# Attention masks cast by ScalarE from one constant, and a new order of all engines in a two-layer attention kernel on eight cores

**Trace summary.** The page is one execution under the profiler, slowest core; times in us unless marked ns, Lnnn a source line. Parts: engine busy times, 40 slices in busy tenths (PEclk is TensorE's granted clock), DMA queues, the critical chain, the costliest instruction groups (busy, mean ns, idle before and its releaser), DMA issues.

```text
span 334.1 us, 6676 instructions; the slowest of 8 cores (330.8 to 334.1 us)
## 1 busy us (share of the span) xinstructions
PE 294.1 (88%) x1602; PEld 187.7 (56%) x1602; DVE 235.2 (70%) x426; ACT 155.9 (47%) x307; POOL 154.6 (46%) x219
## 2 busy tenths in 40 slices
PE   4639999989999999989899987888999999999950
PEld 4538887758686775755565462553444545454340
DVE  5474797768999689759466746957778879764153
ACT  2324333421353036353352355546576675776912
POOL 7774449547467779999979933100000000000014
PEclk9996999999999999999999999959999999999995
DMA  5936778440610072413200022043200000000002
GB/s 127 283 82 159 174 171 207 116 94 2 144 49 1 14 177 64 105 25 73 57 0 3 4 72 57 8 97 89 64 2 2 4 0 1 3 2 3 0 0 63
DMA packets 15259, 21.68 MB, mean 65 GB/s; under 512 B 3244, under 2 KB 6764, under 8 KB 15224
## 3 DMA queue, kind: packets, MB, share of 16 engines
q1 hardware_dynamic: 15224, 21.27, 26.6%
HBM read 3.81 MB, written 0.52 MB: 13 GB/s over the span
## 4 chain that ended last, share of the span: by engine, by line
PE 62%; DVE 9%; issue 8%; SPq 7%; POOL 6%; DMA 4%; ACT 3%; DVEq 0%; POOLq 0%; ACTq 0%
PE ring L966 9%; PE ring L1073 8%; PE attn L982 8%; SPq L850 6%; PE ring L1010 6%; PE attn L956 5%; PE ring L1022 5%; PE ring L936 4%; PE ring L937 3%; PE ring L1044 2%; DMA x<-x_dram 2%; PE ring L999 2%; PE ring L1055 2%; PE ring L1026 2%; POOL probs L1262 2%
## 5 line engine op out<-in xcount | busy, mean ns | idle before, releaser
L1132 ACT ACTIVATE probs<-ring 128x512 f32<-128x512 f32 (+1 forms) x208 | 107.6, 589 | 75.6 <-PE ring L966 26.5
L1513 DVE TENSOR_REDUCE mx<-ring 128x1 fp32r<-128x512 f32 x128 | 79.7, 682 | 29.1 <-PE ring L1073 28.9
L1262 POOL TENSOR_TENSOR probs<-probs 128x256 f32<-128x256 f32 (+2 forms) x64 | 58.2, 925 | 12.9 <-ACT probs L1132 9.6
L1301 POOL TENSOR_SCALAR var<-moments 128x4 f32<-128x4 f32 x10 | 2.3, 234 | 127.5 <-DVE moments L1397 127.1
L1458 DVE TENSOR_REDUCE mx<-ring 128x1 f32<-128x512 f32 x64 | 33.6, 579 | 6.2 <-PE ring L1022 6.1
L1280 POOL TENSOR_TENSOR rqk<-rtmp 128x256 f32<-128x256 f32 x32 | 26.0, 821 | 22.8 <-DVE rtmp L1435 20.6
L982 PE MATMUL attn<-probs,v 128*32 128x512 f32 x256 | 34.1, 604 | 2.3 <-ACT probs L1132 2.3
L956 PE MATMUL attn<-probs,v 128*64 128x512 f32 (+3 forms) x192 | 34.9, 495 | 0.0
L1473 DVE RECIPROCAL ot<-ring 128x256 f32<-128x256 f32 x16 | 27.3, 1735 | 7.5 <-PE ring L1037 7.4
L1435 DVE TENSOR_TENSOR rtmp<-ring,rope 128x512 f32<-128x512 f32 x32 | 21.8, 686 | 11.0 <-PE ring L1010 9.8
L936 PE MATMUL ring<-steps,k 128*128 128x512 f32 (+2 forms) x64 | 23.7, 370 | 0.1
(11 more groups left out here) (133 smaller groups left out, 545.9 us busy)
## 6 DMA issues: line engine op xcount, KB each, us to landing
steps<-hilo SPq DMA_DIRECT2D x24, 256.0 KB, 3.4
steps<-hilo SPq DMA_DIRECT2D x24, 128.0 KB, 3.4
k<-hilo SPq DMA_DIRECT2D x8, 256.0 KB, 3.8
steps<-hilo SPq DMA_DIRECT2D x32, 64.0 KB, 2.0
rope<-rope_in_dram SPq DMA_DIRECT2D x2, 512.0 KB, 8.9
k<-hilo SPq DMA_DIRECT2D x8, 128.0 KB, 3.4
k<-hilo SPq DMA_DIRECT2D x16, 64.0 KB, 2.0
qs<-hilo SPq DMA_DIRECT2D x16, 64.0 KB, 2.0
```

The costliest lines, as they stand in the source:

```text
L1132: nc.scalar.activation(probs[:, SLOT_OF[u], c0:c1], bank_of(item)[:, c0:c1], ACT.Exp, scale=SCALE1 if item[0] == "unit1" else SCALE2).then ...
L1262: add(a[:, q0:], a[:, q0:], probs[:, SLOT_OF[u], c0:c0 + HALF - q0], ALU.add).then_inc(sum_done, 1)
L1513: last = V.tensor_reduce(mx2[:, a, b, HT * h + qb:HT * h + qb + 1], m[:, :], AX_X, ALU.max)
```

**Old kernel.**

| what | value |
|---|---|
| median of 3 runs | 336.41 us (335.49 to 336.88) |
| profiled execution, its own time | 336.91 us |
| its span (slowest core, core 6) | 334.1 us |
| spans of the 8 cores | 330.8 to 334.1 us |
| TensorE matmuls (PE) busy | 294.1 us, 88% |
| VectorE (DVE) busy | 235.2 us, 70% |
| ScalarE (ACT) busy | 155.9 us, 47% |
| GpSimd (POOL) busy | 154.6 us, 46% |

**Task.**

```python
x = x + _layernorm(attn(_layernorm(x), Wq, Wk, Wv, Wo))     # 8 heads of 64, RoPE
x = x + _layernorm(ffn(_layernorm(x), router_prob, ...))    # routed second attention, 8 heads of 16

# the first one, per head
scores = einsum('bhqd,bhkd->bhqk', rope(q), rope(k)) * scale
scores = where(tril(ones(t, t)), scores, -inf)              # causal mask
probs = softmax(scores)
```

**Patch.** The masks: VectorE's four instructions (two casts and two that build `qmask`) are dropped. ScalarE makes two casts in their place. `qmask` is gone; for the maxima the matmul now takes the mask block as its stationary operand and the padded identity `ipad` as the moving one, which gives the transposed mask. The number of matmuls is the same. TensorE waits for ScalarE's count in place of VectorE's.

The order: durations in the table are set anew (most are longer), `PULL` holds new numbers for all groups, `SLACK` goes from 0.91 to 1.84 and `STAY` from 484.1 to 474.2. `max2` now depends in the table on the clearing of its keys too, and `split` on ScalarE waits for the later of both rotated quarters in any order.

```diff
-    "masks": "V", "consts": "G", "blank": "G", "mark1": "S",
+    "masks": "A", "consts": "G", "blank": "G", "mark1": "S",
...
-    "recip": (1.72,), "scale": (0.61,), "oproj": (3.6,), "x1": (0.61,),
-    "xnT": (0.44, 0.68), "proj2": (0.9, 1.1, 0.75, 5.0), "v2p": (0.9, 0.61), "max2": (0.23, 0.6),
+    "recip": (1.72,), "scale": (0.61,), "oproj": (3.6,), "x1": (0.8,),
+    "xnT": (0.44, 0.68), "proj2": (0.9, 1.25, 0.65, 5.0), "v2p": (0.9, 0.61), "max2": (0.23, 0.6),
...
-    (("stats", "x", 0), "V"): 4.9, (("stats", "x", 1), "V"): 7.9, (("y0T", 0), "P"): 6.0, (("wsplit", 0), "A"): 7.4,
-    (("wsplit", 1), "A"): 13.2, (("wsplit", 4), "A"): 13.9, (("masks",), "V"): 14.1, (("rot", 0, "k", 0), "V"): 11.2,
+    (("stats", "x", 0), "V"): 5.2, (("stats", "x", 1), "V"): 8.5, (("y0T", 0), "P"): 6.0, (("wsplit", 0), "A"): 7.8,
+    (("wsplit", 1), "A"): 13.6, (("wsplit", 4), "A"): 14.3, (("masks",), "A"): 15.0, (("rot", 0, "k", 0), "V"): 11.2,
...
-        return 1.4 if engine == "V" else 2.3 if item[1] == "y" else 1.75
+        return 1.35 if engine == "V" else 3.0 if item[1] == "y" else 2.0
...
-        return 0.8 if engine == "A" else 1.05
+        return 0.8 if engine == "A" else 1.4
...
-        return {"P": own, "A": 0.06 + (c1 - c0) / 1200, "G": 0.95 if len(groups) == 2 else 1.24}[engine]
+        return {"P": own, "A": 0.06 + (c1 - c0) / 1200, "G": 1.25}[engine]
...
-            out["P"] += [(("proj2", a, "q", h // 4), "S"), (("proj2", b, "k", h // 4), "S")]
+            out["P"] += [(("proj2", a, "q", h // 4), "S"), (("proj2", b, "k", h // 4), "S"), (("clear", "k", b), "S")]
...
-SLACK, RESERVED, STAY = 0.91, 0, 484.1
+SLACK, RESERVED, STAY = 1.84, 0, 474.2
...
-        qmask = sb("qmask", [P, 3 * P], F32R)
-        identr = sb("identr", [P, P], F32R)
+        ipad = sb("ipad", [P, 3 * P], F32R)
+        identr = ipad[:, P:2 * P]
...
-                        pe.wait_ge(vec_done, after("vec_done", ("masks",)))
+                        pe.wait_ge(evac_done, after("evac_done", ("masks",)))
...
-                        last = mm(m[:, multiplied - 2 * P:multiplied], identr[:], qmask[:, at:at + 2 * P],
+                        last = mm(m[:, multiplied - 2 * P:multiplied], kmask[:, P:2 * P], ipad[:, at:at + 2 * P],
                                   start=False, stop=True, skip_group_check=True)
...
-                act.wait_ge(rope_done, after("rope_done", ("rot", n, w, 1)))
+                act.wait_ge(rope_done, after_all("rope_done", [("rot", n, w, x) for x in range(2)]))
...
+                if k == "masks":
+                    act.wait_ge(mask_loaded, 16)
+                    act.wait_ge(ident_loaded, 16)
+                    act.wait_ge(masks_zeroed, 2)
+                    nc.scalar.copy(identr, ident[:])
+                    nc.scalar.copy(kmask[:, P:2 * P], mask32[:]).then_inc(evac_done, 1)
...
-                if k == "masks":
-                    dve.wait_ge(mask_loaded, 16)
-                    dve.wait_ge(ident_loaded, 16)
-                    dve.wait_ge(masks_zeroed, 2)
-                    V.tensor_copy(identr[:], ident[:])
-                    V.tensor_copy(kmask[:, P:2 * P], mask32[:]).then_inc(link, 1)
-                    ch.wait()
-                    V.tensor_scalar(mask32[:], mask32[:], -1.0, MASKED, ALU.mult, ALU.add).then_inc(link, 1)
-                    ch.wait()
-                    last = V.scalar_tensor_tensor(out=qmask[:, P:2 * P], in0=ident[:], scalar=-MASKED, in1=mask32[:],
-                                                  op0=ALU.mult, op1=ALU.add)
```

More of the change, by code:

```diff
@@ L205 @@
     "split": (0.53, 0.65), "stack": (2.75,), "unit2": (0.23, 0.49), "pv2": (0.9,), "sum1": (0.95,),
-    "recip": (1.72,), "scale": (0.61,), "oproj": (3.6,), "x1": (0.61,),
-    "xnT": (0.44, 0.68), "proj2": (0.9, 1.1, 0.75, 5.0), "v2p": (0.9, 0.61), "max2": (0.23, 0.6),
+    "recip": (1.72,), "scale": (0.61,), "oproj": (3.6,), "x1": (0.8,),
+    "xnT": (0.44, 0.68), "proj2": (0.9, 1.25, 0.65, 5.0), "v2p": (0.9, 0.61), "max2": (0.23, 0.6),
     "top2": (0.22, 0.17, 0.5), "oev": (0.49,), "wts": (0.6, 0.2), "o2T": (0.44, 1.1), "aoT": (0.44, 0.49),
-    "resid": (1.6, 0.8), "fproj": (0.9, 0.47), "add": (0.65,), "store": (0.5,), "clear": (4.3, 0.5), "masks": (1.0,),
+    "resid": (1.6, 0.8), "fproj": (0.9, 0.47), "add": (0.65,), "store": (0.5,), "clear": (4.3, 0.5), "masks": (0.5,),
     "consts": (1.3,), "blank": (1.8,), "mark1": (0.5,),
@@ L249, in time_of @@
     if k == "norm":
-        return 0.8 if engine == "A" else 1.05
+        return 0.8 if engine == "A" else 1.4
     if k == "normp":
-        return 0.75
+        return 0.88
     if k == "o2T" and engine == "V":
-        return 1.8 if item[3] else 0.36
+        return 1.95 if item[3] else 0.4
     if k == "unit1":
@@ L354, in needs @@
             if item[1] == 0:
-                out["P"].append((("masks",), "V"))
+                out["P"].append((("masks",), "A"))
         if k == "max2":
             _, a, b, h, _ = item
-            out["P"] += [(("proj2", a, "q", h // 4), "S"), (("proj2", b, "k", h // 4), "S")]
+            out["P"] += [(("proj2", a, "q", h // 4), "S"), (("proj2", b, "k", h // 4), "S"), (("clear", "k", b), "S")]
         if k == "top1" and item[1] >= 2:
@@ L534 @@
 PE_JOBS = ACT_FREES + DVE_FREES
-ACT_DOES = tuple(k for k in ACT_FREES if k != "oproj") + ("y0T", "wsplit", "split", "oev", "wts", "norm", "resid")
+ACT_DOES = tuple(k for k in ACT_FREES if k != "oproj") + ("y0T", "wsplit", "split", "oev", "wts", "norm", "resid", "masks")
 POOL_TILES = ("normp", "resid")
-DVE_DOES = tuple(k for k in DVE_FREES if k != "sum1") + ("stats", "split", "recip", "scale", "x1", "proj2", "wts", "add", "masks")
+DVE_DOES = tuple(k for k in DVE_FREES if k != "sum1") + ("stats", "split", "recip", "scale", "x1", "proj2", "wts", "add")
 DVE_FREE_RUNNING = ("recip", "max1", "max2", "rot", "split", "proj2", "top1")
-LINKS = {"stats": 1, "wts": 1, "masks": 2}
+LINKS = {"stats": 1, "wts": 1}
 def increments(item):
@@ L577 @@
 PULL = {
-    "V 0": -9.2, "V 1": 5.1, "V 2": -7.2, "V 3": 16.9, "V 4": -35.8, "V 5": -67.1, "V 6": 8.3, "V 7": -8.8,
-    "add 0": -21.6, "add 1": 20.4, "aoT 0": -1.4, "aoT 1": -1.9, "blank": -2.7, "clear k": -36.0, "consts": -17.7,
[27 rows of a table removed]
+    "V 0": 5.4, "V 1": 61.5, "V 2": 12.7, "V 4": -0.9, "V 5": 18.8, "V 7": -18.6, "add 0": -3.1, "add 1": -13.5,
+    "aoT 0": 1.6, "aoT 1": 1.0, "blank": -11.4, "clear k": 26.8, "clear q": 6.2, "consts": -6.6, "fproj 0": -0.7,
[26 rows of a table added]
 }
-SLACK, RESERVED, STAY = 0.91, 0, 484.1
+SLACK, RESERVED, STAY = 1.84, 0, 474.2
 def takes_bank(item):
@@ L939, in unit1 @@
                         at = c0 - (q0 - m0)
-                        last = mm(s[:, at:at + 2 * P], identr[:], kmask[:, P - (q0 - m0):3 * P - (q0 - m0)],
+                        last = mm(s[:, at:at + 2 * P], identr, kmask[:, P - (q0 - m0):3 * P - (q0 - m0)],
                                   start=False, stop=True, skip_group_check=True)
@@ L1156, in job @@
                     wsplit(item)
+                    return
+                if k == "masks":
[4 more added lines that the diff above has]
+                    nc.scalar.copy(kmask[:, P:2 * P], mask32[:]).then_inc(evac_done, 1)
                     return
@@ L1559, in _ @@
             V.memset(kmask[:].bitcast(F32), 0.0).then_inc(masks_zeroed, 1)
-            V.memset(qmask[:].bitcast(F32), 0.0).then_inc(masks_zeroed, 1)
+            V.memset(ipad[:].bitcast(F32), 0.0).then_inc(masks_zeroed, 1)
             for item in ORDER["V"]:
```

**Predicted.** Except at its ends the kernel was taken as bound by TensorE, busy 294.1 of 334.1 us, so only idle and lower-clock time could be won: 336.4 - 3 - 1 - 0.5 = 331.9 us, range 327.0 to 337.5.

**After the run.** The kernel now needs 0.56% less time.

| | before | after |
|---|---|---|
| median of 10 runs | 336.57 us (335.49 to 337.35) | 334.37 us (334.12 to 335.75) |
| ratio to before, 95% interval | | 0.9944 (0.9930 to 0.9957) |
| span, slowest core | 334.1 us | 332.3 us |
| span, mean of the 8 cores | 332.5 us | 330.3 us |
| idle time of TensorE (PE), mean of the cores | 38.7 us | 34.6 us |

The kernel became faster by 2.2 us between the medians (by the ratio 0.56%, or 1.9 us), where 4.5 us were forecast; the time lies in the range. In some executions of a kernel, whatever the kernel, the cores of one half of the chip, or of both, show a lower clock throughout and the time is longer; these stand in the medians but not in the ratios, nor in the mean spans over executions given further down. The page of the kernel after, its slowest core (core 4): busy time, and the clock of TensorE in tenths over 40 slices of the span.

A forecast was written before the change was run, and what follows sets the result against it.

The forecast's parts named there:

- The masks' term: At the start: without VectorE's four mask instructions (3.18 us), TensorE starts at about 21.3 and not 24.44 us: -3 us.
- The clock's term: Behind TensorE's gap at the start: lower clock loses about 3.1 us of full-speed work; a third counted as saved, -1 us.
- The step that failed: New order, acting everywhere: at most 3.7 us to be had between 216 and 224 us; -0.5 us counted, nothing for tail.
- the rival: Middle: new TensorE wait, about 3 us idle plus 3.1 us lost work, ending at 339.5 us; chance of slower 0.15.

**Why the prediction was right on the masks and wrong on the sum.**

The forecast was 331.9 us: 3 us by taking VectorE's four mask instructions out of the start, 1 us of clock behind it, 0.5 us by the new order. Measured were 334.37 against 336.57 us, ratio 0.9944 (0.9930 to 0.9957), so 2.2 us and not 4.5 us. The main cause of the gain is that TensorE's first product for V no longer waits behind the masks; the gain is half of the forecast because the new order brings nothing more at that place, and loses in the second layer what it wins in the middle of the kernel.

That account comes from marks, instants at which each kernel begins the same matmul, averaged over the eight cores. The kernel after is ahead by 2.2 us at the first layer's first maxima and wins 2.1 us more up to the first product for the second layer's scores (153.3 against 155.4 us); from there to the end it loses 2.1 us.

**The masks' term was right in kind and too large.** With the masks alone on ScalarE and the old order kept, the kernel took 333.31 us, ratio 0.9911 (0.9892 to 0.9930), 3.0 us less by the ratio and 3.3 us by the medians. The forecast moved TensorE's start by the whole time that VectorE was held, about 3 us. It moved by 2.1 us in the mean core, and the idle time of the first 40 us fell by 1.9 us: with the masks gone, GpSimd worked without a pause from 16.45 to 22.04 us, and its own chain became the limit. The lead of the mean core was 3.5 us at the first maxima and still 3.6 us at the end of the span.

**The clock's term was right in kind and near in size.** In the mean core the half clock in the first 40 us went from 9.0 to 4.7 us with the masks alone, and the busy time lost to it from 3.8 to 2.2 us, 1.6 us against the 1 us counted. In a second kernel with the same instructions up to 190 us 2.8 us were still lost, and in the kernel after 2.9 us. So of the 4 us forecast for the masks and the clock together, the masks alone brought 3.5 us in the first 40 us, and the kernel after 2.3 us.

**The step that failed: "the new order ... I count -0.5 us", added to the masks as if the two were independent.** Put on top of the masks, the new order made the kernel slower, not faster: ratio 0.9944 against 0.9911, 1.1 us, and 330.2 against 328.9 us in the mean span over all executions. Three things stood in the step's place.

- Both halves of the change cure the same wait. In the new order GpSimd makes the low part of wv before the rotation's sum that hangs on VectorE. With that order and the masks still on VectorE, TensorE started at 20.20 us although VectorE was held until 20.21 us, and the kernel took 333.79 us, ratio 0.9922 (0.9895 to 0.9949), no slower than with both. From the instruction of GpSimd that opens this chain to TensorE's start it is 7.8 us in the kernel before, 5.7 us with the masks alone, 5.3 us with the order alone and 5.7 us with both. The gain of the start can be had once.
- The new order wins in the middle, a term that the sum put at nothing. From the first maxima to the second layer's scores the four kernels with the old order there need 155.1 to 155.4 us, the four with the new one 153.3 to 153.6 us, and TensorE's idle time between 40 and 200 us is 7.0 us before and 3.9 us after.
- The new order loses time in the second layer. This is the main cause of the missing half. In the mean core the kernel after leads by 4.4 us (190.02 to 185.65 us) where the second layer's scores begin, and ends 2.2 us ahead. From there to the end it needs 144.6 us; before needed 142.5 us, the masks alone 142.6 us. That it is the order of this part was shown by crossing the two orders: the old order up to about 190 us and the new one behind it took 336.72 us, ratio 1.0010 (0.9987 to 1.0032), against 0.9911 (0.9892 to 0.9930) with the old order throughout and the masks in the same place. Of that difference about 1.4 us lie right behind the place where the orders are joined and don't occur in the kernel after. The reverse, new and then old, needs 142.9 us for the part; its time of 334.17 us (ratio 0.9896 to 0.9946) is too scattered to tell it from the kernel after by the slowest core, but its mean span over ten executions is 328.7 us against 330.2 us.

Where the second layer loses is seen from its 128 score products, always in the same sequence. Of the 2.0 us between 144.6 and 142.6 us, 0.6 us fall up to score product 17 and 0.4 us from there to 33, 1.3 us fall between 33 and 65 (27.7 against 26.4 us on every core, at full clock), 0.9 us between 65 and 128, and the tail gives back 1.3 us; in the last two the new order does the end of the first half's tokens sooner, among the scores (on core 0 GpSimd is busy 2.5 us between 240 and 320 us, and before not at all). Why 33 to 65 takes longer isn't settled: making maxima and scores take turns on TensorE brought 0.25 of the 1.3 us.

**What was right of the rival.** The strongest way to a slower kernel was said to be a new wait of TensorE in the middle with a clock drop behind it, worth 6 us. Such a wait is there, for a transfer at the seam between the layers, 2.9 to 5.0 us by core, and the half clock between 200 and 240 us lasts 11.5 us in place of 8.5 us. But the clock had fallen before the wait began, on every core (core 4: half clock from 210.1 us, wait from 215.0 us), and the kernel before has waits of 1.0 to 2.1 us in the same part: lost work rose there only from 3.6 to 3.8 us and idle time from 5.3 to 5.7 us. It was a small part of the loss.

**The profile's busy time misleads here.** The forecast held that with the same matmuls only idle time and time at a lower clock could be won. Yet on the slowest core PE busy rose from 294.1 to 297.6 us; in the mean core it rose by 1.8 us, and idle time fell by 4.0 us, of which only 2.2 us reached the end. The Trainium skill, "Trainium Kernel Development and Optimization", Performance Expectations, says that matmul busy time is a bad metric of how near a kernel is to the hardware's limit, because matmuls are pipelined, and that the share of LDWEIGHTS is a good one. The trace agrees: from score product 33 to 65 PE busy is 27.2 of 27.7 us in the kernel after against 26.2 of 26.4 us with the masks alone, for equal work, a nearly full engine in both, while the time of weight loads (PEld) is 13.0 against 13.1 us, a share of 0.47 against 0.50.

**What to carry to other kernels.**

When a change has two halves, look whether both shorten the same wait before adding their gains, and try each alone: here each alone brought as much as both or more. Compare two orders by marks, the instants at which the same pieces of work begin, not by busy and idle time, which hid 1.0 us of loss inside busy matmuls. An order made anew for the whole program can win in one part and lose as much in another; taking the new order for one part and the old for the other shows which, though the joint itself can cost time, here perhaps 1.4 us.

**What was not expected of the hardware.**

Three of the four mask instructions on VectorE ended when the GpSimd instruction beside them did. The timeline of VectorE and of GpSimd in the kernel before, core 6:

```profile
16.64 1.29 POOL L1267 TENSOR_TENSOR wqk_lo<-ot,qs 128x512 fp32r<-128x512 f32 x1 [0.19 <-ACT qs L1148]
17.89 0.74 POOL L1280 TENSOR_TENSOR rqk<-rtmp 128x256 f32<-128x256 f32 x1
18.59 1.27 POOL L1267 TENSOR_TENSOR wqk_lo<-ot,qs 128x512 fp32r<-128x512 f32 x1
```

```profile
17.17 0.85 DVE L1498 CAST identr<-ident 128x128 fp32r<-128x128 f32 x1 [0.31 <-DVE rtmp L1435]
17.93 0.78 DVE L1499 CAST kmask<-mask 128x128 fp32r<-128x128 f32 x1
18.82 1.13 DVE L1501 TENSOR_SCALAR mask<-mask 128x128 f32<-128x128 f32 x1
20.06 0.29 DVE L1503 SCALAR_TENSOR_TENSOR qmask<-ident,mask 128x128 fp32r<-128x128 f32 x1
```

Each of the first three ends within 0.1 us after the GpSimd instruction that began before it (18.02 after 17.93, 18.71 after 18.63, 19.95 after 19.86). The last of the four, at 20.06 us with GpSimd idle, took 0.29 us; the same instruction with GpSimd at work, in the run with the new order and the masks on VectorE, took 1.18 us and ended at 20.21, 0.15 us after GpSimd's 20.06. On ScalarE the same casts took 0.29 and 0.30 us in the kernel after, with GpSimd busy beside them from 18.06 to 19.49 us. So about 2 of the 3.18 us in which the masks held VectorE were waits for GpSimd (an estimate: 3.18 us less four times 0.29 us). The Trainium skill, "SBUF — State Buffer", SBUF: two separate sides, states that VectorE and GpSimd share one pair of ports under an exclusive lock, which a VectorE instruction needs in a two-port mode or with two inputs in SBUF, and which the one that starts first holds for its whole instruction, while ScalarE never waits on anyone. These rows agree: 0.78 to 1.18 us beside GpSimd against 0.29 us without it on VectorE, and 0.29 to 0.30 us on ScalarE beside GpSimd.
